# Two-layer vision tower on eight cores: zero matmuls redistributed, ScalarE's table loads moved, the tokenizer and linear-attention order changed, the router's exponential moved to GpSimd

### Which function is being tuned?

```python
# x: 16 images, 3 x 96 x 96; 36 patches of 768 values each, D = 256, all float32
h = silu(patches @ W1 + b1) @ W2 + b2                  # tokenizer
h = h + block0(layernorm(h))      # linear attention: qf, kf = elu + 1; then a 256-1024-256 gelu FFN
t = layernorm(h)                                       # mixture of experts
shared = gelu(t @ shared_up) @ shared_down             # 2 shared experts
probs = softmax(t @ router_w.T)                        # 16 routed experts
gate = probs where among the 4 largest, else 0         # ties go to the lowest index
h = h + shared + sum_r gate[:, r] * (gelu(t @ routed_up[r]) @ routed_down[r])
# attention over the HEADS of each token: 16 x 16 scores per token
h = h + softmax(Q K^T / 4) V @ Wo + bo
h = h + sum_e gate_e * encoder_layer_e(layernorm(h))   # 4 experts of a full encoder layer
```

### Which lines change?

- `WARM`: the zero matmuls after the tokenizer's first and second part go from 5 to 4 and from 3 to 1, those at `y` from 4 to 2, those ahead of P V (`probs`) from 9 to 13.
- Linear attention: the bias of the output projection goes behind the transposes of Q, the residual behind the products for y; both stood ahead of the K V products.
- ScalarE: the table load of `exp` goes ahead of the first norm, that of `gelu` ahead of the copy of y; the pair of loads around the router's exponential is gone.
- Router: VectorE copies the logits, picks the four largest on them and subtracts the maximum; GpSimd computes e to that power. The choice runs beside the power, and one instruction multiplies by the reciprocal sum and the mask.
- `lead` goes from 3 to 2 and `ahead` from 4 to 3.

```diff
--- before.py
+++ after.py
@@ -53,7 +53,7 @@
 UP_GROUPS = [(e, min(PER_BANK, MOE - e)) for e in range(0, MOE, PER_BANK)]
 
 
-WARM = {"load": 11, "part0": 5, "part1": 3, "norm0": 1, "y": 4, "norm1": 9, "norm2": 9, "norm3": 6, "probs": 9, "heads": 2,
+WARM = {"load": 11, "part0": 4, "part1": 1, "norm0": 1, "y": 2, "norm1": 9, "norm2": 9, "norm3": 6, "probs": 13, "heads": 2,
         "norm4": 8}
 
 
@@ -184,6 +184,7 @@
         mv = sb("mv", [T, 2, 2])
         var_eps = sb("var_eps", [T, 2])
         minus_half = sb("minus_half", [T, 1])
+        euler = sb("euler", [T, 1])
         rstd = sb("rstd", [T, 2])
 
         xt = sb("xt", [P, C, T])
@@ -215,6 +216,7 @@
 
         act_t = scratch[:, 0:MOE * T].rearrange("p (e t) -> p e t", t=T)
         probs = sb("probs", [T, ROUTED])
+        logits = sb("logits", [T, ROUTED])
         gates = sb("gates", [T, ROUTED])
         pick = sb("pick", [T, 4, ROUTED])
         top = sb("top", [T, 8])
@@ -470,7 +472,8 @@
             pool.wait_ge(first_row_zero, 1)
             nc.gpsimd.memset(first_row[0:1], 1.0).then_inc(first_row_set, 1)
             nc.gpsimd.memset(minus_half[:], -0.5).then_inc(half_set, 1)
-            pool.wait_ge(half_set, 1)
+            nc.gpsimd.memset(euler[:], float(np.e)).then_inc(half_set, 1)
+            pool.wait_ge(half_set, 2)
 
             nc.gpsimd.memset(x_pad[:], 0.0).then_inc(x_pad_zero, 1)
             for pad in (qt, on):
@@ -482,8 +485,12 @@
                 for c in range(C):
                     nc.gpsimd.tensor_copy(vx[:, c, i, P:], kc[tokens, K_IMAGE + i:K_IMAGE + i + 1]
                                           .to_broadcast([T, HC])).then_inc(ones_set, 1)
-            for _ in range(3):
+            for _ in range(2):
                 root()
+
+            pool.wait_ge(router_in, 1)
+            nc.gpsimd.tensor_tensor(probs[:], euler[:].to_broadcast([T, ROUTED]), probs[:], ALU.pow).then_inc(router_exp, 1)
+            root()
 
             pool.wait_ge(heads_full, 2)
             pool.wait_ge(residual_dma, 16 * 5)
@@ -601,10 +608,6 @@
             for j, full in ((1, qk_full), (2, v_full), (0, qk_full)):
                 project(qkv_bank[j], xt, "l0_qkv", 3 * D, slice(D * j, D * (j + 1)), start=False).then_inc(full, 1)
 
-            pe.wait_ge(residual_ready, 1)
-            add_bias(total, "l0_out_b")
-            add_residual(total, xa[:])
-
             pe.wait_ge(elu_ready, 1)
             pe.wait_ge(vx_ready, IMG)
             pe.wait_ge(ones_set, IMG * C)
@@ -613,6 +616,8 @@
                                  vx[:, c].rearrange("p i f -> p (i f)"), start=True, stop=True).then_inc(kv_full, 1)
             pe.wait_ge(elu_ready, 2)
             transpose_tokens(a_bank[1], qk).then_inc(q_t_full, 1)
+            pe.wait_ge(residual_ready, 1)
+            add_bias(total, "l0_out_b")
             pe.wait_ge(q_t_ready, 1)
             for c in range(C):
                 pe.wait_ge(kv_ready, c + 1)
@@ -623,6 +628,7 @@
                                             xt[:, c, TOK * i:TOK * i + n], kv[:, c, i], start=True, stop=True)
             last.then_inc(y_full, 1)
 
+            add_residual(total, xa[:])
             stay_warm(f_bank[1], "y")
             pe.wait_ge(y_ready, 1)
             for c in range(C):
@@ -662,7 +668,7 @@
                     product.then_inc(sum_full, 1)
 
 
-            lead = 3
+            lead = 2
             for j in range(lead):
                 ffn_up(j)
             add_residual(total, h[:])
@@ -726,7 +732,7 @@
                 elif r >= 0 and (r % 2 or r == ROUTED - 2):
                     product.then_inc(routed_full, 1)
 
-            ahead = 4
+            ahead = 3
             for e in range(ahead):
                 moe_up(e)
             for e in range(MOE):
@@ -1080,8 +1086,8 @@
                 act_e.wait_ge(tok_full, c + 1)
                 a.activation(xt[:, c], [a_bank[1], a_bank[0]][c][:, 0:T], ACT.Silu, bias=bc("tok_b1", c)).then_inc(tok_ready, 1)
 
+            nc.scalar.preload_act_table_set("exp_and_others")
             norm_taken("g1", "be1")
-            nc.scalar.preload_act_table_set("exp_and_others")
             for n, j in enumerate((1, 0)):
                 f, bank = slice(D * j, D * (j + 1)), [a_bank[0], f_bank[1]][j][0:T, 0:D]
                 act_e.wait_ge(qk_full, n + 1)
@@ -1089,21 +1095,18 @@
                 a.activation(qk_pos[:, f], bank, ACT.Relu).then_inc(elu_exp, 1)
             act_e.wait_ge(q_t_full, 1)
             a.activation(xt[:].rearrange("p c t -> p (c t)"), a_bank[1][:, 0:C * T], ACT.Copy).then_inc(q_t_ready, 1)
+            nc.scalar.preload_act_table_set("gelu_and_others")
             act_e.wait_ge(y_t_full, 1)
             y_t = a_bank[1][:, 0:C * PADDED].rearrange("p (c r) -> p c r", c=C)
             for i in range(IMG):
                 a.activation(xt[:, :, toks_of[i]], y_t[:, :, rows_of[i]], ACT.Copy).then_inc(y_t_ready, 1)
 
             norm_taken("g2", "be2")
-            nc.scalar.preload_act_table_set("gelu_and_others")
             for j in range(FB):
                 act_e.wait_ge(up_full, j + 1)
                 a.activation(hid[:, j], ffn_bank[j % len(ffn_bank)][:, 0:T], ACT.Gelu, bias=bc("l0_b1", j)).then_inc(hid_ready, 1)
 
-            nc.scalar.preload_act_table_set("exp_and_others")
             norm_taken()
-            act_e.wait_ge(router_in, 1)
-            a.activation(probs[:], a_bank[3][0:T, 0:ROUTED], ACT.Exp, bias=lim[:, 0:1]).then_inc(router_exp, 1)
             for g in range(MOE // 2):
                 act_e.wait_ge(moe_up_full, g + 1)
                 a.activation(act_t[:, 2 * g:2 * g + 2].rearrange("p e t -> p (e t)"), f_bank[g % 3][:, 0:2 * T], ACT.Gelu
@@ -1315,14 +1318,14 @@
             v.tensor_copy(h[:], total).then_inc(residual_ready, 1)
             norm_taken()
             dve.wait_ge(router_full, 1)
-            v.tensor_reduce(lim[:], a_bank[3][0:T, 0:ROUTED], AX.X, ALU.max, negate=True).then_inc(router_in, 1)
+            step(v.tensor_copy(logits[:], a_bank[3][0:T, 0:ROUTED]))
+            step(v.max(top[:], logits[:]))
+            v.tensor_scalar(probs[:], logits[:], top[:, 0:1], None, ALU.subtract).then_inc(router_in, 1)
+            keep = select(logits[:], top[:, TOPK - 1:TOPK], kc[tokens, K_FIRST:K_FIRST + ROUTED], TOPK, ROUTED, pick)
             dve.wait_ge(router_exp, 1)
             step(v.tensor_reduce(lim[:], probs[:], AX.X, ALU.add))
             step(v.reciprocal(lim[:], lim[:]))
-            step(v.tensor_scalar(probs[:], probs[:], lim[:, 0:1], None, ALU.mult))
-            step(v.max(top[:], probs[:]))
-            keep = select(probs[:], top[:, TOPK - 1:TOPK], kc[tokens, K_FIRST:K_FIRST + ROUTED], TOPK, ROUTED, pick)
-            step(v.tensor_tensor(gates[:], keep, probs[:], ALU.mult))
+            step(v.scalar_tensor_tensor(gates[:], probs[:], lim[:, 0:1], keep, ALU.mult, ALU.mult))
             dve.wait_ge(shared_full, 1)
             step(v.tensor_copy(h[:], total))
             for r in range(ROUTED):
```

### What did one profiled run look like?

One profiled execution on the slowest core, in us unless ns is written; L12 is line 12 of the kernel. 1 busy time (PEld: TensorE's weight loads), 2 busy tenths in 40 slices (PEclk: granted clock), 3 DMA queues, 4 the chain that ended last, 5 costly groups with the idle time before them and its releaser, 6 DMA issues.

```text
span 132.6 us, 3046 instructions; the slowest of 8 cores (129.1 to 132.7 us)
## 1 busy us (share of the span) xinstructions
PE 119.8 (90%) x1175; PEld 105.1 (79%) x1175; DVE 67.2 (51%) x186; ACT 43.2 (33%) x119; POOL 27.4 (21%) x46
## 2 busy tenths in 40 slices
PE   6899697999999999989579899979999999999970
PEld 6798475889989999578457779848889899988960
DVE  0001654510454667748403848889758687651522
ACT  3001641174561214010010234355336356534310
POOL 8400400100100000115001800042153107226201
PEclk9999999999999999999967999999999999999999
DMA  3999999999999999999998731691000100000000
GB/s 64 216 275 286 308 322 300 347 319 319 318 337 339 327 277 255 278 331 414 269 293 308 266 146 50 220 403 59 27 0 22 47 5 0 5 0 0 0 5 22
DMA packets 7439, 25.79 MB, mean 194 GB/s; under 512 B 1349, under 2 KB 2457, under 8 KB 6145
## 3 DMA queue, kind: packets, MB, share of 16 engines
q1 hardware_dynamic: 7136, 25.33, 60.3%
q10 hardware_dynamic: 290, 0.28, 0.7%
HBM read 24.86 MB, written 0.07 MB: 188 GB/s over the span
## 4 chain that ended last, share of the span: by engine, by line
PE 68%; DVE 12%; issue 8%; DMA 4%; POOL 3%; ACT 2%; POOLq 0%; DVEq 0%; ACTq 0%
PE f_bank L924 7%; PE f_bank L949 7%; PE f_bank L549 6%; DMA scratch<-in_patches 4%; PE f_bank L695 4%; PE a_bank L536 4%; POOL rstd L465 3%; PE a_bank L718 3%; PE a_bank L659 3%; PE a_bank L900 3%; PE a_bank L783 3%; DVE h L1335 2%; PE a_bank L577 2%; PE f_bank L536 2%; PE s_bank L718 2%
## 5 line engine op out<-in xcount | busy, mean ns | idle before, releaser
L465 POOL TENSOR_TENSOR rstd<-var_eps,minus_half 72x1 f32<-72x1 f32 x14 | 8.4, 603 | 92.2 <-DVE var_eps L1228 83.6
L924 PE MATMUL f_bank<-x,w 128*128 128x72 f32 x128 | 21.5, 260 | 0.2 <-ACT x L1159 0.2
L549 PE MATMUL f_bank<-zeros 128*128 128x128 f32 x134 | 19.7, 304 | 1.1 <-DVE zeros L1263 1.1
L549 PEld LDWEIGHTS f_bank<-zeros 128*128 128x128 f32 x134 | 18.5, 216 | 2.6 <-DVE zeros L1263 1.1
L924 PEld LDWEIGHTS f_bank<-x,w 128*128 128x128 f32 x128 | 19.0, 191 | 1.4 <-issue 0.8
L949 PE MATMUL f_bank<-w,hid 128*72 128x128 f32 x96 | 17.6, 274 | 0.0
L1171 ACT ACTIVATE hid<-f_bank,bias 128x72 f32<-128x72 f32 x32 | 10.2, 319 | 14.8 <-PE f_bank L924 14.5
L1226 DVE BATCH_NORM_STATS2 stats<-a_bank 72x6 f32<-72x256 f32 x4 | 1.7, 429 | 19.8 <-PE a_bank L659 7.4
L695 PE MATMUL f_bank<-xt,w 128*128 128x72 f32 x72 | 11.4, 258 | 0.0
L695 PEld LDWEIGHTS f_bank<-xt,w 128*128 128x128 f32 x72 | 10.2, 191 | 0.0
L949 PEld LDWEIGHTS f_bank<-w,hid 128*72 128x72 f32 x96 | 10.1, 145 | 0.0
(11 more groups left out here) (216 smaller groups left out, 229.9 us busy)
## 6 DMA issues: line engine op xcount, KB each, us to landing
w<-in_weights SPq DMA_DIRECT2D x10, 1024.0 KB, 22.4
w<-in_weights SPq DMA_DIRECT2D x6, 768.0 KB, 21.3
w<-in_weights SPq DMA_DIRECT2D x9, 512.0 KB, 19.0
w<-in_weights SPq DMA_DIRECT2D x11, 256.0 KB, 18.2
w<-in_residuals SPq DMA_DIRECT2D x5, 288.0 KB
w<-w SPq DMA_DIRECT2D x18, 36.0 KB
scratch<-in_patches ACTq DMA_DIRECT2D x1, 216.0 KB, 5.9
kc<-in_constants SPq DMA_DIRECT2D x1, 208.0 KB, 9.9
```

Of the source, the lines that this page charges most:

```text
L465: nc.gpsimd.tensor_tensor(rstd[:, n:n + 1], var_eps[:, n:n + 1], minus_half[:], ALU.pow).then_inc(rstd_ready, 1)
L549: nc.tensor.matmul(o[:, 0:P], zeros[:], zeros[:], start=True, stop=True)
L924: product = nc.tensor.matmul(up_place(j), weight(f"e{e}_up", k, FF, slice(P * j, P * (j + 1))), x1[:, k], start=k == 0, stop=k == C - 1)
```

### How fast was the old version?

| what | value |
|---|---|
| median of 3 runs | 134.29 us (134.25 to 137.98) |
| profiled execution, its own time | 134.86 us |
| its span, slowest core (cores 129.1 to 132.7) | 132.6 us |
| busy: PE, weight loads, DVE, ACT, POOL | 119.8, 105.1, 67.2, 43.2, 27.4 us |
| zero matmuls (L549), 134 records | 19.7 us |
| ScalarE's four table loads between 14 and 40 us, core 4 | 1.28 us each, from 14.69, 26.33, 32.60 and 37.48 us |
| granted TensorE clock from 66.5 to 71 us, cores 0 to 7 | 1.00, 0.62, 0.66, 0.63, 0.50, 1.00, 1.00, 1.00 |
| PE's share of the chain that ended last | 68% |

### What was expected?

Stages were taken as chained through TensorE: certain terms together 1.6 us less, 132.7 us, and about another 1.8 us if the slowest cores keep the clock, 130.9 us. Predicted 131.0 us, range 129.3 to 133.2.

### What happened to the run time?

Change in run time: -2.7%.

The changed kernel takes 131.02 us (median of 4 runs, 130.81 to 131.18), the kernel before 134.83 us beside it (134.25 to 137.98): ratio 0.9734, 95% interval 0.969 to 0.9779. Ratios here leave out the longest executions of a kernel, in which the cores of a die or a single core had a lower clock; where that matters, the times of all runs are given. The profiled execution took 130.81 us, its slowest core 128.4 us.

What follows compares the result with a forecast made beforehand.

Steps and rivals of the forecast that it cites:

- the idle time ahead of P V is what the fillers close: Ahead of P V: added zero matmuls close the wait; if the slowest cores keep the clock, about another 1.8 us won.
- The 1.4 us gap: Gap in the tiny products of P V, expected to stay even if the slowest cores keep the clock.
- The forecast gain of 1.8 us for the clock: Output projection behind P V: about 1.8 us if the slowest cores keep the clock, held somewhat likelier than not.
- bind nothing in the chain of waits: All stages: weights arrive well ahead of their use, so they cost nothing in the chain through TensorE.
- the forecast 0.7 us: Tokenizer: three zero matmuls taken out, each 0.24 us and on the chain, save 0.7 us.
- 0.3 us forecast: Linear attention: hidden table load and moved bias take away the 0.22 us wait; with 0.1 us at y, 0.3 us.
- 0.75 us forecast: Mixture of experts: 0.26 us gelu wait gone, 0.49 us from one up-projection fewer ahead, releasing VectorE's tail of sums earlier.
- The FFN, forecast at nothing: FFN: keeps the same dense TensorE work, so no gain.
- take 0.96 us where the wait was 0.82 us: Ahead of P V: the four added zero matmuls take longer than the wait they replace, 0.15 us lost.
- The loss of 0.15 us: Ahead of P V: net cost of four added zero matmuls, 0.96 us against a wait of 0.82 us.
- The power on GpSimd: Router, slower side: 16 columns take many times half a microsecond, gates come after 44 us, VectorE's sums are late.

### Why was the prediction right in its total and wrong in its main reason?

The time, 131.0 us forecast, is 131.02 us measured. The sum reached it partly by a wrong cause and partly by luck: it gave some 3.4 us less than 134.29 us, and beside the kernel before, run again at a median of 134.83 us, the change gained 3.8 us.

**The main cause.** More than half of the gain lies between the start of P V and the statistics behind the output projection: on the slowest core 7.10 us before, 4.53 us after, 2.57 of 4.3 us. Most of it is the clock, the rest a shorter pause of TensorE. With its pause of 1.44 us taken off, that core needed 5.66 us before; four other cores, which kept the clock, needed 3.44 us. After, it needs 3.49 us and a pause of 1.04 us. So the clock is worth 2.2 us and the pause 0.4 us.

TensorE pauses where a 16 KB block of its instructions is refilled: in 41 pauses it went on 1.22 to 1.61 us behind the end of a packet of the instruction queue, and the pause moved by eight records when the stream grew by eight. Before, this place lay inside P V, one record ahead of the end of 72 records that take 0.8 us: the pause, 0.66 to 1.49 us on seven cores, held up the last product, the copies behind it and the projection. In the profiled execution the clock fell to 1.2 GHz on four cores, on three with such a pause, and on the fourth, which had none, behind a wait of 2.54 us for the softmax. Over 18 executions of the kernel before (those left out in which a whole die had a clock of 0.82 to 0.86), 83 of 144 core-executions had a mean clock under 0.99, and every execution had such a core. Taking five zero matmuls out of the kernel before, well ahead of P V, which moves the place into the projection and changes no other stage, gave a ratio of 0.9763 by itself, against 0.9734 for the whole change, with none of 32 core-executions under 0.99. So in the kernel before, moving the refill out of P V was enough to keep the clock.

The change takes out five zero matmuls and adds four: the place moves from one record ahead of P V's end to one behind it. That moved the pause off P V, and nobody had meant it. But that this alone keeps the clock in the changed kernel is not shown. With twenty instructions more in the changed kernel the pause was back inside P V, up to 2.21 us long, and only 2 of 32 core-executions lost the clock. So something else keeps the clock there, in the change or in the start that the added waits made 2 us later, and no run says what.

**The step that failed: "the idle time ahead of P V is what the fillers close", and so the cores keep the clock.** Thirteen zero matmuls (fillers) ahead of P V in the kernel before, with nothing else changed, gave 0.9979 (0.9942 to 1.0015), though no idle time was left ahead of P V; 32 of 72 core-executions still had a clock under 0.99. With the four fillers put behind P V instead, the changed kernel took 131.06 us and none of 32 core-executions was under 0.99. With nine fillers it took 130.35 and 130.39 us in the two executions in which no core was at 0.984, less than with thirteen: by the count of instructions the refill then falls inside the projection, where no core paused. In its other two executions, of 132.45 and 133.01 us, one core each lost the clock, in the profiled one behind a wait of 2.16 us for the softmax; whether four fillers more would have kept it there, no run shows. The 1.4 us gap was seen ahead of the run, but taken for something that stays, at no price; moving it off P V in the kernel before brought nearly the whole gain. The forecast gain of 1.8 us for the clock stands against 2.2 us for the clock and 0.4 us for the pause.

**Weights "bind nothing in the chain of waits".** Wrong in the tokenizer. Three fillers fewer gave the forecast 0.7 us on five of the eight cores; on the slowest one the stage took 6.28 us instead of 6.01, as two products waited for weights. Timeline of core 4, after:

```profile
8.65 1.11 PE L584 MATMUL a_bank<-scratch,w 128*128 128x72 f32 x8 [0.16 <-DMA w<-in_weights]
...
10.47 1.08 PE L596 MATMUL a_bank<-w,xt 128*72 128x256 f32 x4 [0.28 <-DMA w<-in_weights]
```

That core had begun 0.63 us earlier, so its statistics still came 0.36 us earlier, at 11.60 instead of 11.96 us.

**Linear attention.** 0.3 us forecast, 0.19 us measured: right, a term sized too large.

**Mixture of experts.** 0.75 us forecast, 0.78 us measured, by the mechanism named: an earlier end of the lead and no table load ahead of gelu, hence an earlier tail of sums. The split was off: 0.33 us for the lead (0.49 forecast), 0.45 us for loads and router (0.26). The FFN, forecast at nothing, gave 0.08 us.

**Four fillers "take 0.96 us where the wait was 0.82 us".** The loss of 0.15 us isn't there on the slowest core: 10.17 us to P V in both kernels, as thirteen zero matmuls took 3.06 us, where nine and the wait had taken 2.17 and 0.82. On cores 5 to 7 that stretch became 0.36 to 0.61 us longer, for a reason that the prediction didn't have: a stage that starts earlier meets the residuals' transfer. Timeline of core 6, after:

```profile
57.31 2.35 POOL L497 TENSOR_TENSOR w<-w 72x1024 f32<-72x1024 f32 x1 [4.51 <-DMA w<-in_residuals]
...
58.56 0.30 DVE L1364 TENSOR_REDUCE scratch<-scratch 128x9 f32<-128x144 f32 x1
58.90 0.93 DVE L1365 TENSOR_TENSOR scratch<-scratch 128x144 f32<-128x144 f32 x1
```

GpSimd's addition waits for that transfer, then runs beside the softmax of the heads, and VectorE's operation on two tensors takes 0.93 us instead of 0.31. In the kernel before, core 2 met the same at a higher price, and that is its wait of 2.54 us:

```profile
60.22 2.35 POOL L490 TENSOR_TENSOR w<-w 72x1024 f32<-72x1024 f32 x1 [5.62 <-DMA w<-in_residuals]
60.35 0.30 DVE L1361 TENSOR_REDUCE scratch<-scratch 128x9 f32<-128x144 f32 x1
60.69 2.04 DVE L1362 TENSOR_TENSOR scratch<-scratch 128x144 f32<-128x144 f32 x1
```

On that core the stretch became 1.54 us shorter. So part of what a core wins or loses here is when that transfer lands.

**The power on GpSimd**, feared in the prediction, took 2.90 us for 16 columns, against 0.55 us for one. VectorE waited 1.58 us for it, early in the stage where it had room: 19.24 us in all.

**What stays open.** What makes a pause cost the clock. A pause of 0.81 us (core 3 before) came with a fall; pauses of 2.21 us with twenty more instructions, and of 1.83 us with four up-projections ahead, came with none; and two cores lost it with no pause, behind waits of 2.54 and 2.16 us, while a wait of 1.78 us, with the four fillers behind P V, cost nothing. No run separates the pause's place from the stretch before it, or shows why the clock holds in the changed kernel with the pause put back into P V. The kernel before with just one zero matmul fewer, which would move the place as the change does and nothing else, was not run.

### What carries over to other kernels?

A pause on "issue" that stays at the same count of instructions while the work around it moves, and ends behind a packet of the instruction queue, was a refill of the instruction stream here; look for one where an engine runs through many short instructions while the DMA engines are busy. Its place moves with every instruction added or taken out ahead of it, so a change of fillers can gain or lose several per cent for reasons that have nothing to do with what it fills: run a control that changes only the count. And before a mechanism is credited with a time that came out as forecast, run its one line alone in the kernel before, and undo it alone in the kernel after: here, moving the refill out of P V in the one and back into it in the other did not give the same answer on the clock.

### What was not expected of the hardware?

- The pause moves record by record with the stream: behind record 71 of P V with nine fillers, behind 63 with thirteen, one record behind P V with one matmul fewer in the stream, behind 63 again with twenty instructions more. Its length varied from nothing to 2.21 us. Each time it ended 1.22 to 1.61 us behind the end of the core's 16 KB packet, and the packet had started only 2.21 to 2.98 us before TensorE went on. The DMA engines were busy meanwhile: on core 4 before their share was 0.97 from 63.79 to 67.23 us.
- Beside GpSimd's addition over 1024 columns (2.35 us), VectorE's TENSOR_TENSOR took 0.93 and 2.04 us instead of 0.31, each time until 0.16 or 0.17 us behind the addition's end, while the TENSOR_REDUCE beside it kept its 0.30 us. The Trainium skill, "GPSIMD Engine Reference", section "1. Specifications", says that GpSimd's SBUF interface is shared with VectorE and contends with VectorE instructions that have two SBUF inputs; these rows agree.
- Forty waits written one behind another on a semaphore long set, at the very start, came with a first tokenizer product some 2 us later; they are no free padding.
